# Decoder layer on one core: PSUM banks divided 3, 2 and 3, inputs in one run per partition, and unread products ahead of the first projection

## The edit

One of the four `shared` banks becomes a third `max_ps` bank, so a `max` unit waits for the reduction of the unit three before it. The host lays out `w_qk`, `x_t`, `w_v` and `b_v` so that each load is one contiguous run per partition. The large `plan` table is loaded later by a step of its own; the first use reads a small `tile_at`. Ten unread products (`fill`), 128x256 each, stand in TensorE's order, six of them ahead of the first projection and four ahead of `rank`. The step `rest` goes from GpSimd to VectorE. The orders of all five engines are written anew; of those only the fronts of TensorE's and VectorE's are shown.

```diff
     "tensor": (
-        ("project", 0, 0), ("rank", 0, 0), ("project", 0, 1), ("project", 0, 2), ("project", 0, 3),
-        ("project", 1, 0), ("project", 1, 1), ("project", 1, 2), ("project", 1, 3), ("project", 2, 0),
-        ("project", 2, 1), ("project", 2, 2), ("max", 0, 0), ("max", 0, 1), ("max", 0, 2), ("max", 0, 3),
+        ("fill", 0, 0), ("fill", 0, 1), ("fill", 0, 2), ("fill", 0, 3), ("fill", 0, 4), ("fill", 0, 5),
+        ("project", 0, 0), ("project", 0, 1), ("project", 0, 2), ("fill", 0, 6), ("fill", 0, 7), ("fill", 0, 8),
+        ("fill", 0, 9), ("rank", 0, 0), ("project", 0, 3), ("project", 1, 0), ("project", 1, 1), ("project", 1, 2),
+        ("project", 1, 3), ("project", 2, 0), ("project", 2, 1), ("max", 0, 0), ("max", 0, 1), ("max", 0, 2),
...
     "vector": (
-        ("plan", 0, 0), ("rope", 0, 0), ("plan", 0, 1), ("rope", 0, 1), ("rope", 0, 2), ("value", 0, 0),
-        ("rope", 1, 0), ("rope", 1, 1), ("rope", 1, 2), ("rope", 2, 0), ("rope", 2, 1), ("value", 1, 0),
-        ("reduce", 0, 0), ("reduce", 0, 1), ("reduce", 0, 2), ("reduce", 0, 3), ("reduce", 0, 4), ("reduce", 0, 5),
-        ("reduce", 0, 6), ("reduce", 0, 7), ("reduce", 0, 8), ("reduce", 0, 9), ("reduce", 0, 10),
-        ("reduce", 0, 11), ("rope", 2, 2), ("back", 3, 0), ("reduce", 1, 0), ("reduce", 1, 1), ("reduce", 1, 2),
+        ("plan", 0, 0), ("rope", 0, 0), ("rope", 0, 1), ("rope", 0, 2), ("rest", 0, 0), ("rest", 0, 1),
+        ("plan", 0, 1), ("rest", 0, 2), ("value", 0, 0), ("rope", 1, 0), ("rope", 1, 1), ("rope", 1, 2),
+        ("value", 1, 0), ("rest", 1, 0), ("rope", 2, 0), ("rest", 1, 1), ("rest", 1, 2), ("reduce", 0, 0),
+        ("reduce", 0, 1), ("reduce", 0, 2), ("reduce", 0, 3), ("reduce", 0, 4), ("reduce", 0, 5), ("reduce", 0, 6),
+        ("reduce", 0, 7), ("reduce", 0, 8), ("reduce", 0, 9), ("reduce", 0, 10), ("reduce", 0, 11), ("rope", 2, 1),
+        ("reduce", 1, 0), ("reduce", 1, 1), ("reduce", 1, 2), ("reduce", 1, 3), ("reduce", 1, 4), ("reduce", 1, 5),
+        ("reduce", 1, 6), ("rest", 2, 0), ("rope", 2, 2), ("reduce", 1, 7), ("reduce", 1, 8), ("reduce", 1, 9),
+        ("reduce", 1, 10), ("reduce", 1, 11), ("put", 3, 0), ("rest", 2, 1), ("rest", 2, 2), ("back", 3, 0),
...
-SHARED = 4
+SHARED = 3
...
-        max_ps = [bank(f"max_ps{i}", [P, 512]) for i in range(2)]
+        max_ps = [bank(f"max_ps{i}", [P, 512]) for i in range(3)]
...
-            load(w_qk[:, :, 0:P], w_qk_view[:, :, 0:P], ld["w_k"])
-            load(xt[:, :, 0, :], xt_view[:, :, 0, :], ld_xt[0])
+            load(w_qk[:, 0, :, :], w_qk_view[:, 0, :, :], ld["w_k"])
+            load(xt[:, 0, :, :], xt_view[:, 0, :, :], ld_xt[0])
...
-            load(plan[:, :], a["plan"], ld["places"])
+            load(tile_at[:, :], a["tile_at"], ld["places"])
...
-            load(bv_all[:, :, :], a["b_v"].rearrange("(o t n) -> o t n", o=1, t=1).to_broadcast([P, NT, KVW]),
+            load(bv_all[:, :, :], a["b_v"].rearrange("p (t n) -> p t n", t=NT),
                  ld["w_v"])
...
                     n = UNITS * G * b + i
-                    if n >= 2:
-                        pe.wait_ge(s["max_red"], n - 1)
-                    ps = max_ps[n % 2]
+                    if n >= 3:
+                        pe.wait_ge(s["max_red"], n - 2)
+                    ps = max_ps[n % 3]
...
                     if i == 0:
-                        pe.wait_ge(ld["w_q1"], 16)
-                    for n in range(2):
-                        pe.matmul(sc_ps[n][:, 0:3 * P], w_qk[:, 0, 0:P], w_qk[:, 0, 0:3 * P], start=True, stop=True)
+                        pe.wait_ge(ld["w_k"], 16)
+                    pe.matmul(sc_ps[i % 2][:, 0:D], w_qk[:, 0, 0, :], w_qk[:, 0, :, :], start=True, stop=True)
...
+                elif name == "rest":
+                    rows = slice(0, P if i else KVW)
+                    dve.wait_ge(s["hi_part"], 3 * b + i + 1)
+                    if b:
+                        dve.wait_ge(s["parts_done"], 3 * b + i - 2)
+                        dve.wait_ge(s["mid_part"], 3 * b + i - 2)
+                    dve.tensor_tensor(qk_rest[rows, i, :], qk_rot[rows, i, :], qk_parts[rows, c, 0, i, :],
+                                      ALU.subtract).then_inc(s["rest_done"], 1)
```

More of the change, by code:

```diff
@@ L81 @@
     "sync": (
[L82 to L96, removed]
@@ L97 @@
-        ("fetch_ex", 3, 6), ("sort_out", 2, 0), ("sort_out", 2, 1), ("fetch_ex", 3, 7), ("fetch_ex", 3, 8),
-        ("fetch_ex", 3, 9), ("fetch_ex", 3, 10), ("store", 0, 1), ("store", 1, 0), ("store", 1, 1),
-        ("store", 2, 0), ("store", 2, 1), ("store", 3, 0), ("store", 3, 1),
+        ("zero", 0, 0), ("load_x", 0, 0), ("move_high", 0, 1), ("fetch", 2, 0), ("move_mid", 0, 1), ("move", 0, 1),
+        ("move_mid", 0, 2), ("move", 0, 2), ("move_high", 0, 2), ("move_high", 1, 0), ("move_mid", 1, 0),
@@ new lines @@
+        ("move", 1, 0), ("load_x", 1, 0), ("load_x", 2, 0), ("load_plan", 0, 0), ("move_max", 0, 0),
+        ("fetch_ex", 0, 0), ("fetch_ex", 0, 1), ("fetch_ex", 0, 2), ("fetch_ex", 0, 3), ("fetch_ex", 0, 4),
+        ("fetch_ex", 0, 5), ("fetch_ex", 0, 6), ("load_x", 3, 0), ("load_o", 0, 0), ("move_max", 1, 0),
+        ("fetch", 3, 0), ("move_high", 2, 0), ("move_mid", 2, 0), ("move", 2, 0), ("fetch_ex", 0, 7),
+        ("fetch_ex", 0, 8), ("fetch_ex", 0, 9), ("fetch_ex", 0, 10), ("fetch_ex", 1, 0), ("fetch_ex", 1, 1),
@@ new lines @@
+        ("fetch_ex", 1, 2), ("fetch_ex", 1, 3), ("fetch_ex", 1, 4), ("sort_in", 0, 0), ("move_high", 3, 0),
+        ("move_max", 2, 0), ("move_mid", 3, 0), ("move", 3, 0), ("fetch_ex", 1, 5), ("fetch_ex", 1, 6),
+        ("fetch_ex", 1, 7), ("fetch_ex", 1, 8), ("fetch_ex", 1, 9), ("fetch_ex", 1, 10), ("load_ffn", 0, 0),
+        ("sort_in", 1, 0), ("sort_out", 0, 0), ("sort_out", 0, 1), ("fetch_ex", 2, 0), ("fetch_ex", 2, 1),
+        ("fetch_ex", 2, 2), ("fetch_ex", 2, 3), ("fetch_ex", 2, 4), ("fetch_ex", 2, 5), ("fetch_ex", 2, 6),
@@ new lines @@
+        ("fetch_ex", 2, 7), ("move_max", 3, 0), ("fetch_ex", 2, 8), ("fetch_ex", 2, 9), ("fetch_ex", 2, 10),
+        ("sort_in", 2, 0), ("fetch_ex", 3, 0), ("fetch_ex", 3, 1), ("sort_out", 1, 0), ("sort_out", 1, 1),
+        ("fetch_ex", 3, 2), ("fetch_ex", 3, 3), ("fetch_ex", 3, 4), ("fetch_ex", 3, 5), ("fetch_ex", 3, 6),
+        ("fetch_ex", 3, 7), ("fetch_ex", 3, 8), ("sort_out", 2, 0), ("sort_out", 2, 1), ("fetch_ex", 3, 9),
+        ("fetch_ex", 3, 10), ("store", 0, 0), ("store", 0, 1), ("store", 1, 0), ("store", 1, 1), ("store", 2, 0),
@@ L100 @@
+        ("store", 2, 1), ("store", 3, 0), ("store", 3, 1),
     ),
     "tensor": (
-        ("project", 0, 0), ("rank", 0, 0), ("project", 0, 1), ("project", 0, 2), ("project", 0, 3),
-        ("project", 1, 0), ("project", 1, 1), ("project", 1, 2), ("project", 1, 3), ("project", 2, 0),
-        ("project", 2, 1), ("project", 2, 2), ("max", 0, 0), ("max", 0, 1), ("max", 0, 2), ("max", 0, 3),
-        ("max", 0, 4), ("max", 0, 5), ("max", 0, 6), ("max", 0, 7), ("max", 0, 8), ("max", 0, 9), ("max", 0, 10),
@@ L106 @@
[L106 to L130, removed]
@@ new lines @@
+        ("project", 1, 3), ("project", 2, 0), ("project", 2, 1), ("max", 0, 0), ("max", 0, 1), ("max", 0, 2),
+        ("max", 0, 3), ("max", 0, 4), ("max", 0, 5), ("max", 0, 6), ("max", 0, 7), ("max", 0, 8), ("max", 0, 9),
+        ("max", 0, 10), ("max", 0, 11), ("project", 2, 2), ("maxrow", 0, 0), ("max", 1, 0), ("max", 1, 1),
+        ("max", 1, 2), ("max", 1, 3), ("max", 1, 4), ("max", 1, 5), ("probs", 0, 0), ("probs", 0, 1),
+        ("max", 1, 6), ("probs", 0, 2), ("max", 1, 7), ("probs", 0, 3), ("max", 1, 8), ("probs", 0, 4),
@@ new lines @@
+        ("probs", 0, 5), ("max", 1, 9), ("probs", 0, 6), ("probs", 0, 7), ("max", 1, 10), ("probs", 0, 8),
+        ("probs", 0, 9), ("max", 1, 11), ("probs", 0, 10), ("probs", 0, 11), ("slots", 0, 0), ("maxrow", 1, 0),
+        ("project", 2, 3), ("pv", 0, 0), ("pv", 0, 1), ("probs", 1, 0), ("probs", 1, 1), ("heads", 0, 0),
+        ("heads", 0, 1), ("project", 3, 0), ("project", 3, 1), ("attnt", 0, 0), ("probs", 1, 2), ("project", 3, 2),
+        ("probs", 1, 3), ("attnt", 0, 1), ("wo", 0, 0), ("wo", 0, 1), ("probs", 1, 4), ("probs", 1, 5),
@@ new lines @@
+        ("max", 2, 0), ("max", 2, 1), ("max", 2, 2), ("probs", 1, 6), ("probs", 1, 7), ("max", 2, 3),
+        ("probs", 1, 8), ("probs", 1, 9), ("max", 2, 4), ("max", 2, 5), ("probs", 1, 10), ("probs", 1, 11),
+        ("max", 2, 6), ("max", 2, 7), ("max", 2, 8), ("max", 2, 9), ("max", 2, 10), ("max", 2, 11), ("pv", 1, 0),
+        ("pv", 1, 1), ("maxrow", 2, 0), ("heads", 1, 0), ("heads", 1, 1), ("gather", 0, 0), ("gather", 0, 1),
+        ("attnt", 1, 0), ("attnt", 1, 1), ("expert", 0, 0), ("wo", 1, 0), ("expert", 0, 1), ("wo", 1, 1),
@@ new lines @@
+        ("probs", 2, 0), ("probs", 2, 1), ("project", 3, 3), ("probs", 2, 2), ("max", 3, 0), ("max", 3, 1),
+        ("probs", 2, 3), ("max", 3, 2), ("probs", 2, 4), ("hidt", 0, 0), ("probs", 2, 5), ("max", 3, 3),
```

(82 more changed lines are left out.)

104 lines of the change are left out of this document (35 added, 69 removed), and 25 rows, old and new, of the table ORDER.

## What the kernel has to compute

```python
def reference(x, token_ids, ctx, Wq, bq, Wk, bk, Wv, bv, Wo, bo, W_up, W_down, W_gate, W_expert):
    # attention: 16 query heads of 16, 4 key/value heads, rotary positions, causal softmax
    x = layernorm(x + attention(x, Wq, bq, Wk, bk, Wv, bv) @ Wo + bo)
    # the token's id chooses one of 4 experts, whose three matrices are the same ctx[e]
    e = minimum(clip(token_ids, 0, 12499) // 3125, 3)
    g = x @ ctx[e].T
    x = layernorm(x + (silu(g) * g) @ ctx[e].T)
    # feed-forward part: a gate weighs one product by its two largest logits
    rw = softmax(top_k(x @ W_gate.T, 2))
    y = relu(x @ W_up.T) @ W_down.T + sum(rw) * (x @ W_expert)
    return layernorm(x + y)
```

## Where the time went without the edit

| what | value |
|---|---|
| median of 3 runs | 163.12 us (161.29 to 163.25) |
| the profiled execution's own time | 162.93 us |
| its span | 161.2 us |
| TensorE matmuls (PE), busy | 140.5 us, 87% |
| TensorE weight loads (PEld), busy | 90.4 us, 56% |
| VectorE (DVE), busy | 106.0 us, 66% |
| GpSimd (POOL), busy | 84.6 us, 52% |
| ScalarE (ACT), busy | 71.9 us, 45% |

### Profiler output for the unedited kernel

One profiled execution on the slowest core, in us unless ns is written; L12 is line 12 of the kernel. 1 busy time (PEld: TensorE's weight loads), 2 busy tenths in 40 slices (PEclk: granted clock), 3 DMA queues, 4 the chain that ended last, 5 costly groups with the idle time before them and its releaser, 6 DMA issues.

```text
span 161.2 us, 3436 instructions
## 1 busy us (share of the span) xinstructions
PE 140.5 (87%) x1058; PEld 90.4 (56%) x1058; DVE 106.0 (66%) x278; ACT 71.9 (45%) x166; POOL 84.6 (52%) x143
## 2 busy tenths in 40 slices
PE   6587957949979997897999999999999999999970
PEld 2256823525533863543857468865355865768850
DVE  1289897895683589922766597745056767765792
ACT  3021341045653458633866386683454154541320
POOL 8053999448550289960573879845314444302512
PEclk9959997595699999999999999999999999999997
DMA  4937489939945884799945793722695670020021
GB/s 133 257 112 276 132 172 146 141 86 290 312 142 67 138 308 135 113 125 258 298 179 152 233 302 137 234 53 88 192 274 185 197 248 1 4 67 2 0 69 65
DMA packets 22434, 25.46 MB, mean 158 GB/s; under 512 B 3216, under 2 KB 16144, under 8 KB 22416
## 3 DMA queue, kind: packets, MB, share of 16 engines
q1 hardware_dynamic: 19920, 22.88, 52.6%
q0 software_dynamic: 576, 1.57, 3.1%
q10 hardware_dynamic: 1920, 0.79, 2.9%
HBM read 17.99 MB, written 3.28 MB: 132 GB/s over the span
## 4 chain that ended last, share of the span: by engine, by line
PE 29%; issue 23%; POOL 17%; DMA 10%; DVE 9%; SPq 3%; ACTq 3%; ACT 3%; POOLq 1%; DVEq 0%
POOL rstd L1113 6%; PE sc_ps L590 6%; DMA bv_all<-in_b_v 5%; PE max_ps L559 4%; POOL y_tok L1167 4%; DMA k_st<-qk_parts 3%; PE shared L415 3%; ACTq L395 3%; SPq L425 3%; POOL veps L1108 3%; DMA q_st<-qk_parts 2%; PE shared L378 2%; PE shared L625 2%; PE max_ps L550 2%; POOL probs L1175 2%
## 5 line engine op out<-in xcount | busy, mean ns | idle before, releaser
L988 DVE TENSOR_REDUCE mx<-max_ps 128x2 f32<-128x512 f32 (+1 forms) x48 | 31.8, 687 | 11.9 <-PE max_ps L559 11.5
L743 ACT ACTIVATE probs<-sc_ps 128x512 f32<-128x512 f32 x48 | 26.7, 596 | 11.4 <-PE sc_ps L590 9.7
L1175 POOL TENSOR_SCALAR_AFFINE_SELECT probs<-probs 128x512 f32<-128x512 f32 x32 | 19.8, 635 | 16.8 <-ACT probs L743 16.8
L1108 POOL TENSOR_SCALAR veps<-mv 128x1 f32<-128x1 f32 x24 | 5.8, 241 | 34.5 <-DVE mv L866 34.2
L415 PE MATMUL shared<-w_ex,xg 128*32 128x256 f32 x352 | 22.5, 381 | 0.0
L559 PE MATMUL max_ps<-k_st,q_st 96*128 96x128 bf16 (+1 forms) x128 | 20.9, 275 | 0.0
L590 PE MATMUL sc_ps<-q_st,k_st 97*128 97x512 bf16 x48 | 17.7, 414 | 0.2
L415 PEld LDWEIGHTS shared<-w_ex,xg 128*32 128x32 f32 x352 | 11.6, 110 | 9.2 <-issue 1.9
L559 PEld LDWEIGHTS max_ps<-k_st,q_st 96*128 96x128 bf16 x128 | 12.6, 108 | 5.3 <-issue 2.2
L1113 POOL TENSOR_TENSOR rstd<-veps,half_power 128x1 f32<-128x1 f32 x24 | 14.0, 585 | 2.1 <-POOL veps L1108 0.2
L1139 POOL TENSOR_TENSOR qk_rot<-rc,rs 128x256 f32<-128x256 f32 (+1 forms) x12 | 8.6, 726 | 12.0 <-ACT qk_parts L757 4.3
(11 more groups left out here) (103 smaller groups left out, 254.1 us busy)
## 6 DMA issues: line engine op xcount, KB each, us to landing
w_ex<-in_w_ex SPq DMA_DIRECT2D x44, 256.0 KB, 3.4
q_st<-qk_parts SPq DMA_DIRECT2D x18, 128.0 KB, 4.4
xt<-in_x_t SPq DMA_DIRECT2D x4, 256.0 KB, 3.8
x_bo<-in_x SPq DMA_DIRECT2D x4, 256.0 KB, 6.5
out<-y_out SPq DMA_DIRECT2D x8, 128.0 KB, 1.7
k_st<-qk_parts ACTq DMA_DIRECT2D x24, 32.0 KB, 3.9
q_st<-qk_parts SPq DMA_DIRECT2D x12, 64.0 KB, 2.7
...
```

Of the source, the lines that this page charges most:

```text
L743: act.activation(probs[:, i, :], sc_ps[n % 2][:, :], ACT.Exp, scale=SCALE)\
L988: dve.tensor_reduce(mx[:, c, int(u > 0), h:h + nh, g // 2], max_ps[n % 2][:, :].rearrange("p (h k) -> p h k", h=nh), AX.X, ALU.max).then_i ...
L1108: pool.tensor_scalar(veps[:, k, t:t + 1], mv[:, k, t, 1:2], EPS, None, ALU.add)\
L1175: pool.affine_select(out=block_p, in_=block_p, compare_op=ALU.is_ge, fill=0.0, base=0, pattern=[[0, R], [1, P]], channel_multiplier=-1)\
```

## A guess before measuring

It took TensorE to bound the kernel from about 43 us. Front gain 5.0 - 1.2 - 2.2 = 1.6 us, perhaps one more, another 1 us later, less 0.5 us in the tail: forecast 160.0 us, from 155.0 to 165.5.

## Timing with the edit

Change in run time: +2.1%.

The changed kernel took 166.91 us in the median of four runs (165.14 to 168.49), the kernel before 162.98 us beside it: a ratio of 1.021, with a 95% interval from 1.013 to 1.029. It is slower, where a gain was forecast.

What follows compares the result with a forecast made beforehand.

Steps and rivals of the forecast that it cites:

- the premise that the stage keeps its length: From about 43 us TensorE's work stays the same; fewer shared banks may cost 0.5 us, in the tail.
- The gain in the front: VectorE's idle 5.0 us from 25 to 43 us, less 1.2 and 2.2: some 1.6 us, perhaps one more.
- The unread products: Six ahead of the first projection cost about 3.4 us; it ends near 9.6 us, so 2.2 us are lost.
- The cost of `rest` on VectorE: Seven steps ahead of batch 1's last reduction, 3.0 us; 1.76 us of back go behind it: 1.2 us net.
- The smaller gain that was forecast behind the front: Fewer waits of max units later than the front may bring another 1 us.
- The way to the other side: TensorE waits for evacuations through saturated stage and tail, front clock falls: about 167.0 us; slower by over 2% had 0.20.

## Afterwards

### Why the prediction was wrong

The forecast was 160.0 us, a gain; the changed kernel took 166.91 us, a ratio of 1.021 (1.013 to 1.029) to the kernel before.

**The main cause: the stage that TensorE fills became longer, because TensorE waits more in it, and the front gave nothing back.** From the first value product to the last product the changed kernel took 111.3 us where the kernel before took 106.8. TensorE's work there stayed the same (103.3 us busy, 102.7 before), but its idle time doubled, from 4.0 to 8.0 us. (These are traces of single executions, and the changed kernel's was its longest; a variant with two late steps exchanged, which takes about the same time, needed 109.9 us for the stage.) The first value product came 0.7 us later, not earlier. Two parts of the change are shown to cost time by themselves. The new division of the banks alone, under the old orders, lengthened that stage to 110.8 us and gave a ratio of 1.029 (1.015 to 1.043). The unread products alone, in the old kernel, gave 1.015 (1.008 to 1.021), in the trace ahead of the stage alone (106.5 us from the first value product to the last); the changed kernel without them came down to 164.18 us, a ratio of 1.012 (1.002 to 1.022). How the longer stage of the changed kernel divides between the lost bank and the new orders is not shown.

**The step that failed is the premise that the stage keeps its length, with half a microsecond for the fewer shared banks.** The prediction took TensorE's unchanged work for an unchanged stage, let the change act only by how early the stage begins and by the tail, and put 0.5 us in the tail for three shared banks instead of four. The division alone lengthened the stage by 4.0 us. From 43 to 140 us six new waits of TensorE, 4.1 us in all, ended when an earlier step's bank had been read. The hint was in the profile before: TensorE had no wait of that kind in this stage and was 98% busy from 100 to 125 us. A rotation with few waits says that four banks suffice, not that three would; most readers of a bank take 0.3 to 0.6 us behind a product of 0.4 to 2.8 us, and with three banks TensorE runs only two steps ahead of its readers. In the changed kernel, whose orders are new, such waits come to 1.4 us in that stretch, and longer ones end with operands: 2.7 us with the second norm's rows, 1.0 us with sorted rows. That the new orders trade waits for banks against waits for operands is a reading of these rows and not shown by a run of its own.

**The gain in the front was sized by idle time and did not come.** The prediction let the third bank for the maxima take back up to 5.0 us of VectorE's idle time between 25 and 43 us, and counted on 1.6 to 2.6 us net. The idle time did fall, to 2.2 us, and with the new division alone the first value product came 1.5 us earlier. But VectorE's idle time was one wait among several in a row. In the changed kernel TensorE waited 3.13 us, from 14.5 us on, for the shared bank of the plan's ranks, which VectorE had not read yet, and 1.8 us for the keys of batch 1, which DMA has to move before their score products can start; without the unread products, the same two waits took 3.2 and 2.4 us. The first of them was not in the sum. It is no price of the bank alone: with four shared banks under the new orders 2.3 us of it remained.

**The unread products were priced about right.** They were to delay the first rope by 2.2 us; it was 1.74 us late (9.15 us against 7.41), and at 7.37 us without them. A higher clock did not pay for them. In the changed kernel the granted clock from 25 to 35 and from 35 to 43 us, 0.66 and 0.57 before, was 1.00 and 0.79 with them and 0.83 and 1.00 without; in the old kernel they came with 1.00 instead of 0.66 in the first stretch, and the time still rose, by the ratio of 1.015.

**The cost of `rest` on VectorE was too small in the sum and bought nothing when taken away.** It was put at 3.0 us for seven steps in the front; they took 4.3 us. With all twelve moved back to GpSimd, and without the unread products, the reductions of the row maxima began 2.1 us earlier, but TensorE then waited 3.19 us for the moved keys, and the ratio was 1.014 (1.006 to 1.023) against 1.012 with `rest` on VectorE.

**The smaller gain that was forecast behind the front came.** Waits of the `max` units from 43 to 140 us fell from 1.9 to 0.6 us, where 1 us had been forecast.

**The way to the other side that the prediction named was right in part.** It said that with three shared banks TensorE waits for evacuations (the reading out of a bank) in the saturated stage, with 167.0 us. The division alone shows just that. Its other half, a clock that falls in the front all the same, did not happen, and in the changed kernel waits for operands are the larger part; that 167.0 lies so near 166.91 is luck.

**What stays open.** With two banks for the maxima and four shared, the new orders took 170.66 us, a ratio of 1.054 (1.041 to 1.067), with 9.4 us of waits for reductions, so under them the third bank for the maxima is worth having. Three, two and four banks together would be nine, so the new orders could not be run with both. What remains is a ratio of 1.012 without the unread products, with a stage still 2.8 us longer than before. One wait of 2.3 us in it could be moved away by exchanging two late steps, without a gain in time (ratio 1.026, 1.017 to 1.035). Which further steps of the new orders hold the rest was not found. The new input layout was not timed cleanly: the run that had it alone also loaded a table too late and waited 4.4 us for it. In its trace the first rope did not start earlier (7.53 us against 7.41), and the stage took 106.6 us, as before.
